# Two-batch token routing in a vision tower with experts: seven expert tiles between the last group's attention steps, weights streamed per tile, tokens gathered by a table

### Which function is being tuned?

```python
h = patches(x) @ tok_W                                   # [32, 64, 768] @ [768, 256]
h = h + attn(layernorm(h))                               # 16 heads of 64, W_qkv [256, 3072], W_out [1024, 256]
h = h + ffn(layernorm(h))

def ffn(x):                                              # u in the kernel
    hn = layernorm(x) * ln1_g + ln1_b
    x = x + softmax(q @ k.T / 4) @ v @ wo + bo           # 16 heads of 16
    hn2 = (layernorm(x) * ln2_g + ln2_b).reshape(-1, 256)
    idx = argmax(hn2 @ gate_w + gate_b, axis=-1)         # one of 8 experts
    mid = relu(einsum("th,ehf->etf", hn2, w1) + b1)      # w1 [8, 256, 1024]
    y = einsum("etf,efh->eth", mid, w2) + b2             # w2 [8, 1024, 256]
    return x + y[idx, arange(2048)]
```

### What was edited?

Tokens are routed in two batches. The logits of the first 14 token tiles are known when the last full pass ends; each expert's full tiles of 128 among them are counted, and the first seven (there are at least seven in all) are made slot tiles 0 to 6. They run between the last group's second attention's steps. The other 16 slot tiles hold everything left, and are routed after the last gate. Rows are no longer scattered: each group's rows and residual go to device memory (`kept_rows`) as they are made, a table built by matmuls with one-hot matrices says which token each slot holds, and GpSimd gathers each slot tile by an indirect DMA. Weights are streamed per slot tile (2.1 MB each, 23 times) into 7 buffers that lie in the tower's memory, so that the w1 copies of VectorE and ScalarE go. The output of the w2 matmuls is double-buffered. At the start the load of the attention weights waits for the features, the sorting of those weights is divided otherwise, and the filler matmuls are 16 and 4 instead of 8 and 10. ScalarE does a group's fold after two of its copies instead of before, and the transposed probabilities of the first attention have one buffer less.

```diff
-KEPT = 2 * HID + 1
+KEPT = 2 * HID
+EARLY_TILES = TILES - GT // P
+EARLY = -((EXPERTS * (P - 1) - EARLY_TILES * P) // P)
+LATE = SLOT_TILES - EARLY
+W_BUFFERS = 7
...
-        probsT = sb("probsT", [P, 2, 2, PAIRS // 2, P], where=tower)
+        probsT = sb("probsT", [P, 2, PAIRS // 2, P], where=tower)
...
+        stream_w = sb("stream_w", [P, W_BUFFERS, KH * FFN + KF * HID])
...
@ sync
             for k in range(KH):
                 if k == 0:
-                    sync.wait_ge(patches_stored, 16)
-                else:
                     sync.wait_ge(features_landed, 32)
                 sync.dma_start(qkv_raw[:, k, :], qkv_w[k * P:(k + 1) * P, :]).then_inc(qkv_landed[k], 16)
...
+            def store_kept(g):
+                sync.wait_ge(norm["2"]["out"], per_group(2, g, 2))
+                sync.wait_ge(residual_kept, per_group(2, g, 2))
+                sync.dma_start(kept_rows[bass.ds(g * GT, GT)].rearrange("(j p) h -> p j h", p=P), kept[:])\
+                    .then_inc(kept_stored, 16)
...
+            def load_weights(n):
+                if n == 0:
+                    proj.wait_read(sync, Part("final"), "out1")
+                if n >= W_BUFFERS:
+                    score.wait_full(sync, Part("last"), f"d{n - W_BUFFERS}")
+                e = sync.value_load(expert_of[0:1, n:n + 1], min_val=0, max_val=EXPERTS - 1)
+                buffer = n % W_BUFFERS
+                sync.dma_start(stream_w1[:, buffer], w1[bass.ds(e, 1)].rearrange("e (k p) f -> p (e k) f", p=P))\
+                    .then_inc(w_landed[buffer], 16)
+                sync.dma_start(stream_w2[:, buffer], w2[bass.ds(e, 1)].rearrange("e (c p) h -> p (e c) h", p=P))\
+                    .then_inc(w_landed[buffer], 16)
+
+            sync.wait_ge(experts_known, 1)
+            for n in range(EARLY):
+                load_weights(n)
+            store_kept(GROUPS - 1)
+            sync.wait_ge(experts_known, 2)
+            for n in range(EARLY, SLOT_TILES):
+                load_weights(n)
...
@ gpsimd
-            for t in range(TILES):
-                to_slots = bass.IndirectOffsetOnAxis(ap=slot_of[:, t:t + 1], axis=0)
-                pool.indirect_dma_start(out=slot_rows, out_offset=to_slots, in_=kept_all[:, t], in_offset=None)\
-                    .then_inc(scattered, 16)
...
+            def gather(n):
+                buffer = n % 2
+                if n == 0 or n == EARLY:
+                    pool.wait_ge(rows_known, 1 if n == 0 else 2)
+                    pool.wait_ge(kept_stored, 16 * (GROUPS if n == 0 else GROUPS + 1))
+                if n >= 2:
+                    turn.wait_full(pool, last, f"t{n - 2}")
+                    pool.wait_ge(slot_based, n - 1)
+                rows = kept_rows[0:EARLY_TILES * P] if n < EARLY else kept_rows
+                pool.indirect_dma_start(out=slot_in[:, buffer], out_offset=None, in_=rows,
+                                        in_offset=bass.IndirectOffsetOnAxis(ap=row_of[:, n:n + 1], axis=0))\
+                    .then_inc(slot_in_landed[buffer], 16)
+
+            def base(n):
+                buffer = n % 2
+                e = pool.value_load(expert_of[0:1, n:n + 1], min_val=0, max_val=EXPERTS - 1)
+                pool.wait_ge(slot_in_landed[buffer], 16 * (n // 2 + 1))
+                if n >= 2:
+                    score.wait_read(pool, last, f"d{n - 2}")
+                pool.tensor_tensor(slot_base[:, buffer], slot_in[:, buffer, HID:2 * HID], b2_rows[:, bass.ds(e * HID, HID)],
+                                   ALU.add).then_inc(slot_based, 1)
+
+            def store(n):
+                buffer = n % 2
+                score.wait_read(pool, last, f"d{n}")
+                pool.indirect_dma_start(out=out_rows,
+                                        out_offset=bass.IndirectOffsetOnAxis(ap=token_of[:, n:n + 1], axis=0),
+                                        in_=slot_out[:, buffer], in_offset=None, bounds_check=IMAGES * TOKENS - 1,
+                                        oob_is_err=False).then_inc(slot_out_stored[buffer], 16)
+
+            root("u", last.f)
+            root("1", last.f)
+            gather(0)
+            gather(1)
+            pool.wait_ge(b2_landed, 16)
+            base(0)
+            for r in range(2):
+                scale_probs("f", of_strip(r), r, last.f)
+            bo_to_u(last)
+            for r in range(2, STRIPS):
+                scale_probs("f", of_strip(r), r, last.f)
+            gather(2)
+            base(1)
+            store(0)
...
+            for n in range(EARLY, SLOT_TILES):
+                if n + 2 < SLOT_TILES:
+                    gather(n + 2)
+                if n + 1 < SLOT_TILES:
+                    base(n + 1)
+                store(n)
...
@ vector
+            choose(Part("final"), EARLY_TILES)
+            normed("u", u, h2, last.f)
...
+            count("ranksA", EARLY_TILES)
+            normed("1", z1, u, last.f)
+            full_tiles()
+            experts_of(0, EARLY)
+            slots("ranksA", EARLY_TILES, EARLY, True)
+            place(EARLY_TILES, EARLY)
+            fqk1_out(last)
+            look_up("tableA", 0, EARLY)
+            for r in range(2):
+                minus_max("f", of_strip(r), r, last, strip_ring[r], f"fs{r}", last.f)
+            rows_in(0)
+            for r in range(2, STRIPS):
+                minus_max("f", of_strip(r), r, last, strip_ring[r], f"fs{r}", last.f)
+            for r in range(STRIPS):
+                row_sums("f", of_strip(r), r, last.f)
+            rows_in(1)
+            mid_half(0)
...
+            logits_out(last)
+            choose(last, TILES)
+            mid_half(5)
+            rows_in(6)
+            rows_out(4)
+            count("ranksB", TILES)
+            tiles_left()
+            experts_of(EARLY, LATE)
+            slots("ranksB", TILES, LATE, False)
+            place(TILES, LATE)
+            mid_half(6)
+            rows_out(5)
+            look_up("tableB", EARLY, LATE)
+            rows_out(6)
+            rows_in(EARLY)
+            rows_in(EARLY + 1)
+            mid_half(EARLY)
+            for n in range(EARLY, SLOT_TILES):
+                if n + 1 < SLOT_TILES:
+                    mid_half(n + 1)
+                if n + 2 < SLOT_TILES:
+                    rows_in(n + 2)
+                rows_out(n)
...
@ tensor
-            keep_busy(8)
+            keep_busy(16)
             pe.wait_ge(features_landed, 32)
-            keep_busy(10)
+            keep_busy(4)
...
+            ranks("ranksA", 1, EARLY_TILES)
+            turn_rows(last, "hnT", z1, norm["1"]["out"], last.f)
+            fqk(last)
+            table("tableA", 1, EARLY_TILES, EARLY)
+            fscores(last)
+            fvalues(last)
+            turn_in(0)
+            up(0)
+            turn_in(1)
+            up(1)
+            turn_in(2)
+            down(0)
+            turn_probs(last, "f", 0, last.f)
+            up(2)
+            fmix_values(last, 0)
+            turn_probs(last, "f", 1, last.f)
+            turn_in(3)
+            down(1)
+            fmix_values(last, 1)
+            fout(last, 0)
+            up(3)
+            fout(last, 1)
+            turn_in(4)
+            down(2)
+            up(4)
+            turn_rows(last, "z2T", z2, norm["2"]["out"], last.f)
+            turn_in(5)
+            down(3)
+            gate(last)
+            up(5)
+            ranks("ranksB", 2, TILES)
+            turn_in(6)
+            down(4)
+            up(6)
+            down(5)
+            table("tableB", 2, TILES, LATE)
+            down(6)
+            turn_in(EARLY)
+            up(EARLY)
+            turn_in(EARLY + 1)
+            for n in range(EARLY, SLOT_TILES):
+                if n + 1 < SLOT_TILES:
+                    up(n + 1)
+                if n + 2 < SLOT_TILES:
+                    turn_in(n + 2)
+                down(n)
```

More of the change, by code:

```diff
@@ L61 @@
 class Part:
-    PHASES = {"start": "n", "first": "cn", "body": "cfn", "final": "cf", "last": "f"}
+    PHASES = {"start": "n", "first": "cn", "body": "cfn", "final": "cf", "last": "fm"}
     def __init__(self, kind, i=None):
@@ L87, in __init__ @@
         self.uses = {kind: [u for u in uses if u[1] in phases] for kind, phases in Part.PHASES.items()}
-        assert all(len(u) % 2 == 0 for u in self.uses.values())
+        if last is not None:
+            self.uses["last"] = last
+        assert all(len(u) % 2 == 0 for kind, u in self.uses.items() if kind != "last")
     def _where(self, kind, step):
@@ L283, in vit_tower @@
             ("fpT10", "f", 2), ("fpT11", "f", 2), ("pT00", "c", 1), ("pT01", "c", 1), ("pT10", "c", 1),
[1 row of a table removed]
[1 row of a table added]
+            last=[("hnT", "f", 1), ("t0", "m", 1), ("t1", "m", 1), ("t2", "m", 1), ("fpT00", "f", 2), ("fpT01", "f", 2),
+                  ("fpT10", "f", 2), ("fpT11", "f", 2), ("t3", "m", 1), ("t4", "m", 1), ("z2T", "f", 1), ("t5", "m", 1),
+                  ("t6", "m", 1)] + [(f"t{n}", "m", 1) for n in range(EARLY, SLOT_TILES)])
```

(231 more changed lines are left out.)

564 lines of the change are left out of this document (241 added, 323 removed), and 4 rows, old and new, of tables (proj, turn).

### What did one profiled run look like?

One profiled execution on the slowest core, in us unless ns is written; L12 is line 12 of the kernel. 1 busy time (PEld: TensorE's weight loads), 2 busy tenths in 40 slices (PEclk: granted clock), 3 DMA queues, 4 the chain that ended last, 5 costly groups with the idle time before them and its releaser, 6 DMA issues.

```text
span 764.0 us, 16934 instructions
## 1 busy us (share of the span) xinstructions
PE 648.4 (85%) x6439; PEld 530.6 (69%) x6440; DVE 367.1 (48%) x891; ACT 246.6 (32%) x479; POOL 211.2 (28%) x344
## 2 busy tenths in 40 slices
PE   1588999999999999999999999954403999999995
PEld 1574785885785786786785786743303999999994
DVE  0125358358458448547547636725412444344341
ACT  0315135235325424434433523512111323323220
POOL 2052005104203303213212312302161233333332
PEclk9999999999999999999999999976656999999998
DMA  8763140050050041032023000079346111211110
GB/s 191 234 168 91 42 126 2 21 145 0 0 158 7 0 121 44 0 99 66 0 82 82 0 1 2 2 274 374 123 173 253 41 50 48 59 54 42 55 38 0
DMA packets 31195, 62.45 MB, mean 82 GB/s; under 512 B 2543, under 2 KB 19472, under 8 KB 29249
## 3 DMA queue, kind: packets, MB, share of 16 engines
q1 hardware_dynamic: 27184, 52.98, 23.3%
q0 software_dynamic: 3072, 7.54, 3.0%
q10 hardware_dynamic: 912, 1.57, 0.8%
HBM read 43.45 MB, written 19.55 MB: 82 GB/s over the span
## 4 chain that ended last, share of the span: by engine, by line
PE 74%; DVE 9%; issue 5%; DMA 4%; ACT 4%; POOL 3%; ACTq 0%; DVEq 0%; POOLq 0%; SPq 0%
PE proj L1107 25%; PE mix L1107 11%; PE score L1107 11%; PE proj L1169 6%; PE proj L1122 6%; DVE max_f L650 3%; PE turn L1218 3%; PE mix L1254 2%; PE score L1187 2%; POOL slot_rows L581 2%; PE score L1204 2%; ACT folds L971 2%; PE mix L1236 2%; DVE fprobs L652 1%; DMA features<-patches 1%
## 5 line engine op out<-in xcount | busy, mean ns | idle before, releaser
L1107 PE MATMUL proj<-zT,qk_w 128*128 128x256 f32 x512 | 118.2, 385 | 1.4 <-ACT zT L938 1.4
L1107 PEld LDWEIGHTS proj<-zT,qk_w 128*128 128x128 f32 x512 | 96.0, 192 | 16.6 <-issue 1.8
L1107 PEld LDWEIGHTS score<-slot_inT,w_now 128*128 128x128 f32 x736 | 87.2, 195 | 5.4 <-issue 2.4
L1107 PE MATMUL score<-slot_inT,w_now 128*128 128x128 f32 x736 | 87.7, 278 | 3.7 <-issue 2.1
L1107 PE MATMUL mix<-expert_w,midT 128*128 x368 | 83.3, 379 | 0.7 <-DVE slot_out L907 0.7
L1107 PEld LDWEIGHTS mix<-expert_w,midT 128*128 128x128 f32 x368 | 68.1, 190 | 9.4 <-issue 1.1
L508 POOL TENSOR_TENSOR fprobs<-fprobs,rsum_f 128x512 f32<-128x512 f32 x32 | 32.7, 1042 | 142.2 <-DVE rsum_f L659 142.2
L1085 ACT ACTIVATE midT<-score,b_now 128x128 f32<-128x128 f32 x92 | 26.2, 368 | 122.3 <-PE score L1107 122.3
L1107 PE MATMUL proj<-out_w_sb,oT 128*128 128x256 f32 x256 | 59.1, 384 | 7.3 <-ACT oT L938 6.7
L1169 PE MATMUL proj<-v_w,zT 128*64 128x512 f32 x256 | 60.0, 601 | 2.9 <-DVE qkT L683 2.9
L1107 PEld LDWEIGHTS proj<-out_w_sb,oT 128*128 128x128 f32 x256 | 47.3, 190 | 16.3 <-issue 9.9
(11 more groups left out here) (177 smaller groups left out, 1072.4 us busy)
## 6 DMA issues: line engine op xcount, KB each, us to landing
expert_w<-in_L_ffn_w SPq DMA_DIRECT2D x16, 1024.0 KB, 12.7
image_rows<-in_x SPq DMA_DIRECT2D x8, 768.0 KB, 5.3
slot_in<-slot_rows SPq DMA_DIRECT2D x23, 256.5 KB, 2.6
patches<-patch_rows SPq DMA_DIRECT2D x7, 768.0 KB, 4.3
features<-patches SPq DMA_DIRECT2D x14, 384.0 KB, 4.9
slot_rows<-empty_row SPq DMA_DIRECT2D x6, 769.5 KB, 7.4
qkv_raw<-in_L_attn_W_qkv SPq DMA_DIRECT2D x2, 1536.0 KB, 7.1
tok_w_sb<-in_L_tok_W SPq DMA_DIRECT2D x2, 768.0 KB, 11.2
```

The source lines that it names most:

```text
L1107: ins = pe.matmul(out_ap, lhsT, rhs, start=(n == 0), stop=(n == len(pairs) - 1))
```

### How fast was the old version?

| | before |
|---|---|
| time, median of 3 runs | 766.02 us (765.07 to 766.22) |
| time of the profiled execution, its span | 765.72 us, 764.0 us |
| TensorE busy | 648.4 us, 85% |
| VectorE, ScalarE, GpSimd busy | 367.1, 246.6, 211.2 us |
| DMA | 62.45 MB, 82 GB/s over the span |
| mean granted TensorE clock | 0.947 of full speed |

### Did it help?

Slower: a run takes 6.7% more time than it did.

| | before | after |
|---|---|---|
| time | 766.12 us (765.07 to 768.39) | 816.62 us (816.01 to 821.44) |
| span of the profiled execution | 764.0 us | 814.3 us |
| TensorE busy | 648.4 us, 85% | 683.6 us, 84% |
| mean granted clock | 0.947 | 0.932 |
| DMA | 62.45 MB, 82 GB/s | 88.02 MB, 108 GB/s |

The kernel became slower: the ratio of the times is 1.067, with a 95% interval of 1.062 to 1.072. The forecast was 752 us, with 730 to 772 as its range.

What follows compares the result with a forecast made beforehand. TensorE was taken to bound the kernel nearly everywhere except the end of the tower. Idle time after 500 us falling from about 72 to 61 (minus 11), with 3 us more from start and copies, gave 752 us, range 730 to 772.

Steps and rivals of the forecast that it cites:

- The hole of the routing can be filled: End of the tower: tiles 0 to 6, about 51 us of matmuls, fill 43 idle us; 27 us idle estimated in the first batch.
- The start and the passes give a little: Features loaded first, fewer filler matmuls, spread sorting and ScalarE's earlier copies should give 3 us more.
- A stall of 2.4 us a tile behind the store: Late tiles: each gather, behind an earlier tile's store, lands near 713.9 against 711.5 wanted; 31 us for 13 tiles.
- The weights do not bind: Expert tiles: weights streamed at 374 GB/s take 5.6 us a tile, under the tile's 7.24, so should not bind.
- The clock, as the way to slower: Late tiles: stalls halve the clock for some 4 us, costing 2 us more each; about 778 us; slower given 0.18.
- slow case of 778 us: Time if every stall halves the clock for some 4 us and each late tile costs 2 us more.
- TensorE idle for 72 us before and 61 after: TensorE's idle total after 500 us falls from about 72 to about 61 us: minus 11.
- figure of about 725 us for gathers that land in time: Whole kernel: the time falls to about 725 us if the gathers land in time.
- The join: Where the two batches meet: 3 us more idle.

### Why was the prediction wrong?

The main cause of the slower kernel is that each late tile's gather stands behind the store of an earlier tile in GpSimd's queue, so that it starts only when that tile's last matmul group is done and TensorE has only 3.7 us of other work left. With the gather moved ahead of the store, and nothing else changed, the kernel took 734.17 us instead of 816.62. The weight loads that the same matmul group releases lengthen each of these waits: with the order kept and the loads of nine tiles held back, 31 of those 82 us came back.

- **The hole of the routing can be filled: right, in its net size by luck.** From the last full group's end to the end of tile 6, the kernel before took 142.1 us, 60.4 of them idle, and the changed one 109.1. The prediction left 27 us idle in the first batch and counted no new matmul time, which comes to 33 us gained, as measured. But only 20.6 us were idle (109.1 less 88.5 busy), and busy time rose from 81.7 to 88.5 although the first group of tile 7 (3.8 us) had left the stretch. The two table products with one-hot matrices, which the prediction had no term for, took 3.3 and 6.5 us, the second at a granted clock of 0.54.
- **The start and the passes give a little: right, and more than forecast.** The stretch up to the hole became 10 us shorter, against 3 forecast. Five of them are there when the first group's projections start (36.99 instead of 41.99 us); where the others come from no run separates.
- **A stall of 2.4 us a tile behind the store: the mechanism was right, the size was the step that failed.** The prediction let a gather land in 3 us, from the store's 2.7 us in the kernel before, where few transfers run (DMA share 0.15 over the expert tiles). Its own terms, a start at 710.5 and 3 us to land, give 713.5 and a stall of 2.0, not the 713.9 and 2.4 that it states. In the changed kernel it landed in 6.4 us (median), because the load of 2.1 MB of weights is released by the same matmul group and goes out just ahead: in the stall of tile 11 the DMA engines were 97% busy at 349 GB/s. Nine stalls were about 5.6 us (5.25 to 5.86) and four 2.25 to 3.09. When those loads were held back until the gather had landed, gathers landed in 3.7 us, the period fell from 15.3 to 10.3 us, and the kernel took 785.93 us. The Trainium skill, page "DMA: Bandwidth & Descriptors", section "Queues, rings and completion order", says that each DMA engine takes turns between the queues that have work for it; the trace agrees. The second weight load of tile 15 went out from SyncE at 631.98 us and landed 8.2 us later; the gather of tile 11, out from GpSimd 1.4 us behind it, landed 6.6 us after its start, at about the same moment (640 us).
- **The weights do not bind: right for throughput, wrong as a conclusion.** The prediction compared 5.6 us of streaming with 7.24 us of matmuls and stopped. That comparison held: with the gathers early, leaving out the loads of the last nine tiles changed 734.17 us to 731.93 only, and the ranges of the two overlap. But the loads cost latency for whoever travels with them, which no average of bandwidth shows.
- **The clock, as the way to slower: it happened, and it was named, but as a rival.** The second groups behind the long stalls took 5.0 to 6.4 us instead of 3.62, with a granted clock of 0.56 (mostly the lower level, 1.2 GHz) in the window of one. Filler matmuls in nine stalls brought the time from 816.62 to 804.47 us, and eight of the nine groups behind them back to 3.62. The prediction's slow case of 778 us took this for 2.4 us stalls. Neither that case nor the main one joined it with a longer landing, and 816 is beyond both. The Trainium skill, page "TensorE: Matmul & The Clock Gate", section "HAM oscillation — how this bites in real kernels", describes a loop whose every step waits for a DMA and starts slow for it; the late tiles here agree, as each of the nine groups behind a stall of over 5 us took 5.0 to 6.4 us.
- **TensorE idle for 72 us before and 61 after, as the prediction counted it: a term was missing.** Its idle time in the kernel before, by the trace 69.5 us from 500 us on, holds the 8.4 us behind its last matmul (755.6 to 764.0). The 61 is 27, 31 and 3, and has no term for that end, which the changed kernel keeps (805.5 to 814.3 us). The same gap stands in the figure of about 725 us for gathers that land in time: with the gather ahead of the store 734.17 us were measured.

The sum by the traces: 10 us gained ahead of the hole, 33 in it, and 93 lost behind it, where the 16 late tiles took 205.8 us instead of 112.9. Of the 93, nine long periods make 73 (9 x 8.1: about 5.6 us idle, 2 for the slow group, the rest for slow turns), four short ones 12, and the join between the batches 9 (tile 7 ends 16.2 us after tile 6, not 7.2); the last tiles give back 1. The join was forecast at 3. Of its 9 us 4.1 are waits of TensorE, and most of the rest is tile 7's first group, which no longer ran ahead.

### What carries over to other kernels?

When a load moves to an engine that also stores results, write down that engine's queue in order and ask for each load which result it stands behind: a prefetch behind a store that waits for the consumer is no prefetch. Then ask what else the same event releases; a small transfer that goes out with a bulk load can wait on the bulk (here 6.4 us instead of 3.7), so either send the small one a full step earlier or the bulk after it. A stall once a loop is priced with the clock that it costs behind it, not only with its own length.

### What did the runs show of the hardware?

- The landing time of one 256 KB indirect gather (128 rows of 2 KB) from device memory was 3.2 us at its least, 3.5 and 3.7 us at the median where few or no weights travelled with it, and 6.1 to 6.5 us with 2.1 MB loads beside it (up to 7.8 us).
- The length of a single stall did not settle the clock: in the changed kernel the last three, of 3.05 to 3.09 us, were followed by groups of 3.62 us; in the run with filler the last two, of 3.08 us, were followed by groups of 5.31 and 6.38 us. With nine tiles' weight loads held back, a stall of 2.33 us was followed by a group of 5.10 us, and one of 3.77 us by a group of 3.62.
- Matmuls with few columns are not cheap in float32. The table product of the first batch moved 7 columns, and its 28 instructions took 3.29 us at a granted clock of 1.00, 0.12 us each. That is what an instruction with 128 columns takes in the tiles (32 in 3.73 us). The second product, with 16 columns, took 6.52 us for 32 instructions, 0.2 us each, at a granted clock of 0.54.
- TensorE at full clock and a stream of 380 GB/s into on-chip memory ran side by side without slowing the matmuls: with the gather ahead of the store, the groups took 3.73 and 3.62 us with and without it.
